# Down projection as bf16 64-row tiles between the two score steps of a cycle, attention outputs kept in DRAM, sixteen weight tile buffers

**Profile.** How to read it: one execution, slowest core, us unless ns; L and a number is a source line. 1 busy time by engine, 2 the same in 40 slices (tenths; PEclk the granted TensorE clock), 3 DMA queues, 4 the chain that set the end, 5 groups by cost and what they waited for, 6 DMA issues and landing times.

```text
span 1833.6 us, 34603 instructions; the slowest of 8 cores (1819.8 to 1833.6 us)
## 1 busy us (share of the span) xinstructions
PE 1631.4 (89%) x12315; PEld 594.0 (32%) x12380; DVE 777.2 (42%) x1000; ACT 1390.0 (76%) x1568; POOL 230.7 (13%) x335
## 2 busy tenths in 40 slices
PE   3777699995678987799999999999999999999988
PEld 1333345541123422222223422224322234222233
DVE  3416678744785768833112222123231213312233
ACT  2435578746788699899997699996799986899930
POOL 1110111120011001111211021120011210021011
PEclk9887899997899999999999999999899999999999
DMA  8943355368666555721200021030011210320037
GB/s 175 249 163 150 126 196 189 123 211 275 187 174 199 152 199 163 224 64 43 81 30 30 24 57 44 30 84 33 26 34 41 77 34 1 64 64 30 24 126 259
DMA packets 58605, 204.18 MB, mean 111 GB/s; under 512 B 8388, under 2 KB 14532, under 8 KB 56648
## 3 DMA queue, kind: packets, MB, share of 16 engines
q1 hardware_dynamic: 31384, 122.25, 21.2%
q0 software_dynamic: 27056, 79.71, 15.1%
HBM read 159.99 MB, written 41.94 MB: 110 GB/s over the span
## 4 chain that ended last, share of the span: by engine, by line
PE 70%; ACT 9%; DMA 7%; DVE 7%; issue 5%; SPq 0%; ACTq 0%; DVEq 0%; POOL 0%; POOLq 0%
PE pw L1237 14%; PE pw L1145 13%; PE pw L1221 12%; PE pw L1166 12%; ACT PTW L693 7%; PE pw L1175 5%; DMA twb<-wupT 4%; PE pw L1095 4%; PE pw L1083 3%; PE pw L1256 3%; PE pw L1071 3%; PE pt L1053 2%; DMA q_sc<-kst 2%; DVE stat L758 1%; ACT nbuf L597 1%
## 5 line engine op out<-in xcount | busy, mean ns | idle before, releaser
L693 ACT ACTIVATE PTW<-pw 128x1024 bf16<-128x1024 f32 x1024 | 1014.1, 1023 | 92.8 <-PE pw L1147 55.4
L1145 PE MATMUL pw<-attnT,ktg 64*128 64x512 bf16 x1024 | 399.0, 392 | 53.3 <-ACT PTW L693 51.5
L1147 PE MATMUL pw<-attnT,ktg 64*128 64x512 bf16 x1024 | 401.1, 394 | 0.0
L1166 PE MATMUL pw<-PTW,vg 128*32 128x512 bf16 x4096 | 322.8, 393 | 9.6 <-DVE rawb L932 9.6
L1237 PE MATMUL pw<-wdn,hT 128*128 128x512 fp8e4 x1024 | 282.9, 383 | 0.0
L1145 PEld LDWEIGHTS pw<-attnT,ktg 64*128 64x128 bf16 x1024 | 94.3, 93 | 465.5 <-issue 465.0
L1221 PE MATMUL pw<-xf,wup 128*128 128x512 bf16 x1000 | 220.4, 379 | 3.9 <-ACT hT L699 2.2
L1175 PE MATMUL pw<-PTW,ones_bf 128*32 128x512 bf16 x2048 | 203.3, 387 | 0.0
L523 POOL DMA_DIRECT2D recs<-denb x128 | 65.1, 515 | 729.0 <-DVE denb L934 728.8
L932 DVE COPY rawb<-pw 128x512 f32<-128x512 f32 x32 | 22.1, 691 | 296.0 <-PE pw L1166 296.0
L699 ACT ACTIVATE hT<-pw 128x512 bf16<-128x512 f32 x128 | 76.0, 597 | 85.2 <-PE pw L1221 85.1
(11 more groups left out here) (95 smaller groups left out, 1395.0 us busy)
## 6 DMA issues: line engine op xcount, KB each, us to landing
twb<-wupT SPq DMA_DIRECT2D x64, 512.0 KB, 5.1
twb<-wdnT SPq DMA_DIRECT2D x64, 512.0 KB, 4.7
xbuf<-x_rot SPq DMA_DIRECT2D x14, 2048.0 KB, 10.3
kt_sc<-kst POOLq DMA_DIRECT2D x16, 512.0 KB, 8.5
vp_sc<-vst POOLq DMA_DIRECT2D x16, 512.0 KB, 4.1
recs<-denb POOLq DMA_DIRECT2D x128, 64.0 KB, 2.0
twb<-x_rot SPq DMA_DIRECT2D x16, 512.0 KB, 3.7
y_sc<-twb POOLq DMA_DIRECT2D x16, 512.0 KB, 2.9
```

The source lines that it names most:

```text
L693: s.activation(PTW[n % NPT][:, :], pW[n % 2][:, :], AF.Exp, bias=0.0, scale=SCALE).then_inc(a_e, 1)
L1145: t.matmul(pW[n % 2][:, 0:QTS], ktg[0:64, kc * 128:(kc + 1) * 128], attnT[0:64, col:col + QTS], start=True, stop=True)
L1147: t.matmul(pW[n % 2][:, 512:512 + QTS], ktg[64:128, kc * 128:(kc + 1) * 128], attnT[64:128, col:col + QTS], start=True, stop=True).then_in ...
L1166: ins = t.matmul(pNum[quad * 32:quad * 32 + 32, 0:QTS], vg[:, kc * 128 + quad * 32:kc * 128 + quad * 32 + 32], PTW[n % NPT][:, hd * 512:hd ...
```

**Timings so far.**

| what | before |
|---|---|
| time, median of 3 runs | 1833.67 us (1832.43 to 1836.03) |
| time of the profiled execution | 1835.22 us |
| its span (slowest core) | 1833.6 us; all cores 1819.8 to 1833.6 us |
| TensorE busy | 1631.4 us, 89% |
| ScalarE busy | 1390.0 us, 76% |
| VectorE busy | 777.2 us, 42% |
| first and last exponential start | 416.9 and 1759.1 us |
| down-projection matmuls | 1,024, from 791.8 to 1760.9 us |
| DMA | 204.18 MB, 128 weight tile loads of 512 KB |
| chain that ended last | PE 70%, ACT 9%, DMA 7%, DVE 7%, issue 5% |

**Computes.**

```python
xn = layernorm(x)                                   # x: 2 x 8192 x 1024
# attention: 16 heads of 64; keys and values from a stride-2 convolution of xn (4096 rows)
att = softmax(q @ k.T / 8); out = att @ v           # per head
attn = out @ out_w.T + out_b
# ternary feed-forward
alpha = mean(abs(w)); w_t = sign(w) * (abs(w) > 0.5 * alpha)       # w_up: 4096x1024, w_down: 1024x4096
lin(x, w) = (x / (rms(x) + 1e-8)) @ w_t.T
h = gelu(lin(xn, w_up))
y = x + attn + lin(h, w_down)
```

**Change tried.** Down-projection weights become bf16 (`wdn_cols`), and each 128-row matmul becomes two 64-row matmuls whose partial sums go to two PSUM banks; VectorE adds both. They are issued between the two score steps of a cycle, and the values come after the second. Each group of 32 leaves its last cycle empty, and a group waits until the banks of the one before were read. Attention outputs are written over the queries in two buffers `qT` and stored to DRAM (`at_sc`), to be loaded again for the output projection. Weight tiles have sixteen buffers; 21 of the 64 tiles of the second pass are still there from the first and are not loaded again (8 of the up weights, 13 of the down weights). The sums of all 32 up-weight tiles are made in the front stage, where 24 were. The first up burst moves from cycle 66 to 109, the first down from 144 to 116, and the tile visits follow a pace worked out ahead.

```diff
-NFRONT = 24
-THR = (14, 94)
-UPC = (66, 233, 326, 419)
-DNC = ((144, 233), (237, 326), (330, 419), (423, 512))
-R1C = (36, 88, 255, 348)
...
+UPC = (109, 212, 312, 412)
...
+FRONT_SUMS = {("K", 5): {7: 1}, ("V", 5): {3: 1, 4: 1, 5: 1, 6: 1, 7: 1}, ("K", 6): {1: 1, 3: 1, 5: 1, 6: 1, 7: 1},
+              ("V", 6): {g: 1 for g in range(1, 8)}, ("K", 7): {g: 1 for g in range(1, 8)},
+              ("V", 7): {g: 1 for g in range(7)}}
...
+    for j in range(32):
+        add("A", 0, j, up_buf(j))
+    for j in range(8):
+        add("A", 1, j, down_buf(j))
+    for j in range(24, 32):
+        add("C", 0, j, up_buf(j), False)
+    for j in range(24):
+        add("C", 0, j, 3 + j % 8)
+    for j in range(8, 32):
+        add("A", 1, j, down_buf(j))
+    for j in range(19, 32):
+        add("C", 1, j, down_buf(j), False)
+    for j in range(19):
+        add("C", 1, j, j % 3)
+    return out
...
+VL = visit_order()
...
+NBURST = 45 + 32 + 32
+KEPT = TERN_NO[NBURST - 1]
+
+
+def pace():
+
+    out, c, room = {}, 0, 0.0
+    ev = {}
+    v = 32
+    while v < NBURST:
+        r = c % CPB
+        room += 1.80
+        if r == 0 and c > 0:
+            room -= 1.5
+        if r == 5 and c > CPB:
+            room -= 5.6
+        while v < NBURST and room > 0 and r != CPB - 1:
+            kind, wi, j, buf, load = VL[v]
+            out.setdefault(c, []).append(v)
+            room -= 1.3 if kind == "A" else 2.2
+            v += 1
+            if v == 40:
+                ev["thr0"] = c
+                room -= 3.0
+            if kind == "A" and wi == 1 and j == 31:
+                ev["thr1"] = c
+                room -= 9.0
+        c += 1
+    return out, ev
+
+
+VISITS, THR_AT = pace()
+
+
+def dn_bounds():
+
+    out = []
+    for lo, hi in DNC:
+        cuts = [lo + (hi - lo) * g // 8 for g in range(9)]
+        out += list(zip(cuts, cuts[1:]))
+    return out
...
+DNG = dn_bounds()
 
 
 def dn_slots(c):
 
     done = 0
-    for lo, hi in DNC:
-        done += 256 * min(max(c + 1 - lo, 0), hi - lo) // (hi - lo)
+    for lo, hi in DNG:
+        n = hi - lo - 1
+        done += 32 * min(max(c + 1 - lo, 0), n) // n
...
 def dn_groups(c):
 
     return range(dn_slots(c - 1) // 32, dn_slots(c) // 32)
+
...
+OUTC = {out_cycle(b): b for b in range(NBLK)}
+R1C = (THR_AT["thr1"] + 1, UPC[0] + 3, DNG[15][0] - 2, DNG[23][0] - 2)
+XFC = (R1C[0] + 2, UPC[0] + 13, R1C[2] + 2, R1C[3] + 2)
+THR = (THR_AT["thr0"] + 1, R1C[0] + 2)
+assert max(VISITS) < UPC[0]
...
+    qT = [sb(f"qT{i}", [128, NQ], BF16) for i in range(2)]
...
+    wdn_a = sb("wdn_a", [128, 7 * D], BF16)
...
+    attnF = sb("attnF", [128, 6 * NQ], BF16)
+    wdn_b = sb("wdn_b", [128, 25 * D], BF16)
+    tiles = twb + hb + [hacc, obc] + st_a
+    yt = [twb[2], tbx, hacc, hb[0]]
...
+            if c % (NQT * CPB) == 20 and 1 <= g < G - 1:
+                e.wait_ge(v_att, NQT * g)
+                e.dma_start(out=at_sc[(g - 1) * 128:g * 128, :], in_=qT[(g - 1) % 2][:, :]).then_inc(d_at, 16)
+                e.wait_ge(d_at, 16 * g)
+                load_q(g + 1)
...
         def gelu(u, fc):
             s.wait_ge(p_up, FG * u + fc + 1)
-            if fc == 0:
+            if fc == 0 and u == 0:
+                s.wait_ge(v_tern, KEPT)
+            if fc == 0 and u >= 1:
                 s.wait_ge(p_dn, 8 * u)
-            s.activation(hT[:, fc * QTS:(fc + 1) * QTS], pF[(40 * u + fc) % 2][:, 0:QTS], AF.Gelu).then_inc(a_g, 1)
+            s.activation(hT[:, fc * QTS:(fc + 1) * QTS], up_bank(fc)[:, 0:QTS], AF.Gelu).then_inc(a_g, 1)
...
             v.wait_ge(g_xo, t + 1)
-            v.scalar_tensor_tensor(xo[t % 2][:, half * 512:half * 512 + 512], pF[(40 * u + FG + r) % 2][:, 0:512],
-                                   r2t[:, 3 * QSUB + j:3 * QSUB + j + 1],
-                                   xo[t % 2][:, half * 512:half * 512 + 512],
-                                   ALU.mult, ALU.add).then_inc(v_y, 1)
-
-        for c in range(NPAIR + XC + 1):
+            rows = xo[t % 2][:, half * 512:half * 512 + 512]
+            r2 = r2t[:, 3 * QSUB + j:3 * QSUB + j + 1]
+            v.scalar_tensor_tensor(rows, pF[0][:, 0:512], r2, rows, ALU.mult, ALU.add).then_inc(v_y0, 1)
+            v.wait_ge(v_y0, i + 1)
+            v.scalar_tensor_tensor(rows, pF[1][:, 0:512], r2, rows, ALU.mult, ALU.add).then_inc(v_y, 1)
+
...
             i, fc = divmod(k, FG)
             u, r = divmod(i, 8)
             j, half = divmod(r, 2)
-            q = 40 * u + FG + r
             if fc == 0:
-                take_bank(q)
                 if i == 0:
                     t.wait_ge(v_tern, NTERN)
+                else:
+                    t.wait_ge(v_y, i)
                 if r == 0:
                     t.wait_ge(a_g, FG * (u + 1))
+                aux_free()
             col = fc * QTS + j * 128
-            ins = t.matmul(pF[q % 2][:, 0:512], hT[:, col:col + 128],
-                           wdn8[:, fc * D + half * 512:fc * D + half * 512 + 512],
-                           start=(fc == 0), stop=(fc == FG - 1))
+            for h in range(2):
+                ins = t.matmul(pF[h][:, 0:512], hT[h * 64:h * 64 + 64, col:col + 128],
+                               wdn_cols(fc, half * 512, half * 512 + 512, h * 64, h * 64 + 64),
+                               start=(fc == 0), stop=(fc == FG - 1))
             if fc == FG - 1:
                 ins.then_inc(p_dn, 1)
...
         scores(1)
         for c in range(NPAIR + 1):
             scores(2 * c + 2)
+            for k in range(dn_slots(c - 1), dn_slots(c)):
+                down(k)
+            scores(2 * c + 3)
             if c >= 1:
                 values(c - 1)
-            scores(2 * c + 3)
-            for k in range(dn_slots(c - 1), dn_slots(c)):
-                down(k)
```

More of the change, by code:

```diff
@@ L99 @@
[L99 to L102, removed]
+UPC = (109, 212, 312, 412)
+DNC = ((116, 212), (216, 312), (316, 412), (416, 513))
+FRONT_SUMS = {("K", 5): {7: 1}, ("V", 5): {3: 1, 4: 1, 5: 1, 6: 1, 7: 1}, ("K", 6): {1: 1, 3: 1, 5: 1, 6: 1, 7: 1},
+              ("V", 6): {g: 1 for g in range(1, 8)}, ("K", 7): {g: 1 for g in range(1, 8)},
+              ("V", 7): {g: 1 for g in range(7)}}
@@ new lines, in visit_order, with add, up_buf, down_buf @@
+def visit_order():
+    out = []
+    def add(kind, wi, j, buf, load=True):
+        out.append((kind, wi, j, buf, load))
+    def up_buf(j):
+        return 11 + j - 24 if 24 <= j < 29 else j % 3
+    def down_buf(j):
+        if j < 8:
+            return 3 + j
+        if j < 19:
+            return (0, 1, 2, 13, 14, 15)[(j - 8) % 6]
+        if j < 27:
+            return 3 + j - 19
+        return 11 + j - 27 if j < 29 else j % 3
+    for j in range(32):
[13 more added lines that the diff above has]
+    return out
@@ new lines @@
+VL = visit_order()
+ABS_NO = {v: 1 + sum(w[0] == "A" for w in VL[:v]) for v in range(len(VL)) if VL[v][0] == "A"}
+TERN_NO = {v: 1 + sum(w[0] == "C" for w in VL[:v]) for v in range(len(VL)) if VL[v][0] == "C"}
+LOAD_NO = [sum(w[3] == VL[v][3] and w[4] for w in VL[:v + 1]) for v in range(len(VL))]
+NBURST = 45 + 32 + 32
[24 more added lines that the diff above has]
+    return out, ev
@@ L115, in dn_groups, with out_cycle @@
     return range(dn_slots(c - 1) // 32, dn_slots(c) // 32)
+def out_cycle(blk):
+    c = CPB * (blk + 1) + 5
+    while any(len(dn_groups(k)) for k in range(c - 2, c + 2)):
+        c += 1
+    return c
+OUTC = {out_cycle(b): b for b in range(NBLK)}
[3 more added lines that the diff above has]
+assert max(VISITS) < UPC[0]
 def build_nc():
@@ L140, in build_nc @@
     y_sc = nc.dram_tensor("y_sc", [NQ, D], F32)
+    at_sc = nc.dram_tensor("at_sc", [6 * 128, NQ], BF16)
     es = ExitStack()
@@ L193, in build_nc @@
     vg = sb("vg", [128, KVG * 128], BF16)
-    attnT = sb("attnT", [128, G * NQ], BF16)
+    qT = [sb(f"qT{i}", [128, NQ], BF16) for i in range(2)]
     PTW = [sb(f"PTW{i}", [128, 1024], BF16) for i in range(NPT)]
-    rawb = sb("rawb", [128, QTS], F32)
-    denb = sb("denb", [128, QTS], F32)
+    rd = sb("rd", [128, 2 * QTS], F32)
+    rawb, denb = rd[:, 0:QTS], rd[:, QTS:2 * QTS]
+    recs = sb("recs", [128, QTS], F32)
+    hacc = sb("hacc", [128, 1024], F32)
+    obc = sb("obc", [128, D], F32)
+    scope_s = ExitStack()
+    st_a = [sb(f"st_a{i}", [128, WT], F32, scope_s) for i in range(3)]
+    scope_s.close()
+    wdn_a = sb("wdn_a", [128, 7 * D], BF16)
     twb = [sb(f"twb{i}", [128, WT], F32) for i in range(NTWB)]
+    scope_x = ExitStack()
+    tbx = sb("tbx", [128, 1024], F32, scope_x)
+    scope_x.close()
     tb = [sb(f"tb{i}", [128, WT], BF16) for i in range(2)]
+    scope_h = ExitStack()
+    hb = [sb(f"hb{i}", [128, WT], F32, scope_h) for i in range(8)]
+    scope_h.close()
     hT = sb("hT", [128, FG * QTS], BF16)
@@ L221, in build_nc, with att_cols, wdn_cols, squares_buf @@
           for i in range(3)] + [pW3]
+    def att_cols(dc, c):
+        return attnF[:, dc * NQ + c:dc * NQ + c + 128] if dc < 6 else qT[dc % 2][:, c:c + 128]
```

(171 more changed lines are left out.)

54 lines of the change are left out of this document (15 added, 39 removed).

**Estimate beforehand.** It took TensorE in the down stages and one early attention wait as the bounds, with the exponentials limiting next. 1834 - 38 (down cycles) - 24 (wait) + 10 (given back) = 1782 us, range 1764 to 1815.

**Outcome.** The kernel now needs 3.6% less time.

| what | before | after |
|---|---|---|
| time, median | 1833.67 us (3 runs, 1832.43 to 1836.03) | 1766.92 us (4 runs, 1765.33 to 1771.14) |
| span of the profiled execution (slowest core) | 1833.6 us | 1769.4 us (its time 1771.14 us) |
| TensorE busy | 1631.4 us | 1565.8 us |
| ScalarE busy | 1390.0 us | 1354.3 us |
| VectorE busy | 777.2 us | 801.4 us |

The ratio to before is 0.9638, 95% interval 0.9614 to 0.9662: 3.6% faster. It lies in the forecast range of 1764 to 1815 us, 15 us under the forecast 1782 us.

What follows compares the result with a forecast made beforehand.

Steps and rivals of the forecast that it cites:

- the prediction's other two terms: Outside the down cycles: 24 us gained from TensorE's wait for the up weights' sum, and 10 us given back.
- Two changes of shape go, and TensorE's cycle becomes 1.94 us.: Down stages: two of four tile-shape changes, 0.104 us each, go; TensorE's cycle falls from 2.16 to about 1.94 us.
- a pair runs side by side: Down steps: the two 64-row halves run side by side, as the score pair does.
- The exponentials then become the limit, with twice 1.023 = 2.05 us a cycle, and 38 us are gained.: Down cycles: ScalarE becomes the limit at 2.05 us; its 5% lost time over some 760 us gives 38 us.
- TensorE's wait of 24 us for the sum of the up weights' magnitudes goes nearly whole.: Early attention: nearly all of one 23.8 us TensorE wait goes, as all 32 tiles are summed in the front stage.
- 10 us are given back.: 10 us lost to extra front-stage sums, dense early tile traffic, block sums behind late tiles, and groups waiting for PSUM reads.
- the named causes: Eight more VectorE sums, dense first-hundred-cycle traffic, block sums queued behind late tiles, 32 groups awaiting two PSUM reads; 10 us together.
- The attention stores and the halved reloads are off the path.: Attention outputs stored to DRAM and fewer weight tile reloads: claimed off the path, with no term in the sum.
- The rival with unhidden weight loads of the pairs: Down slots cost 0.1 us more, adding 0.09 us a cycle, "356 times 32 us"; about 1850 us; chance of slower 0.10.

**Why the prediction was right in direction and range, and missed in two terms.**

The main cause of the measured gain is two changes of TensorE's tile shape fewer in each cycle that holds down steps. With the down steps as 64-row pairs next to the 64-row score steps a cycle with three down steps takes 1.95 us instead of 2.16. With the 128-row down step put back alone the kernel took 1832.3 us (ratio 0.9986 to before), and with only the order of the cycle put back it stayed at 1766.5 and 1768.0 us. So it is neither the order nor the bf16 weights. The first of these runs also bounds all the rest of the change together: its interval, 0.9968 to 1.0004, leaves it at most 6 us, where the prediction's other two terms made 14. The Trainium skill, "TensorEngine Tiling (Array Packing)", section "Key Properties", states that changing the tiling mode drains the engine. The traces agree in that each change costs time, 0.104 us beyond the 0.216 us slot. They also show that behind a change the weight load starts together with its matmul, and 0.22 us ahead of it where the shape stays.

*Two changes of shape go, and TensorE's cycle becomes 1.94 us.* Right: 1.95 us for a cycle with three down steps, 1.94 on average. That a pair runs side by side was right too: three pairs take 0.65 us, three slots.

*The exponentials then become the limit, with twice 1.023 = 2.05 us a cycle, and 38 us are gained.* This step failed. The duration of one exponential was taken for the pace of many. In a stretch without down steps of the kernel before 23 exponentials take 21.46 us, 0.93 us apart, so ScalarE's limit is 1.86 us a cycle. TensorE stayed the limit at its own 1.94 us: in 100 us of a down stage it waited for ScalarE 1.5 us in all, though ScalarE was busy for 99.3 of them. The gain per cycle was 0.19 us instead of 0.11. From cycle 144 to the end that made 67 us. The same slip was in reading ScalarE's idle time: it was idle 5% of the time before, and a cycle could still become 9% shorter, because exponentials closer together overlap instead of leaving gaps. The kernel before even showed it: 169 exponentials of 1.023 us are 172.9 us, more than the 171.5 us in which they were busy.

*TensorE's wait of 24 us for the sum of the up weights' magnitudes goes nearly whole.* Wrong: it fell from 21.4 to 14.8 us (median of the cores). All 32 sums stand in VectorE's program for the front stage, but that is their place and not their time: the last of them is made 26 us after the first exponential has begun, while the DMA engines are busy 0.97 to 0.99 of the time and VectorE waits for the tiles. And the consumer was moved forward as well, from cycle 12 to cycle 5. Nor would it have paid to remove the wait: with the sum taken over 24 tiles the wait vanished, 21.2 us appeared where TensorE waits for VectorE to read the first block's sums, and the kernel took 1766.0 us. With half of each of 24 tiles loaded it took 1758.2 and 1762.9 us, so the loads are one part of the lateness; how the rest is divided between the remaining full DMA queues and VectorE's own work wasn't tried.

*10 us are given back.* Nearly right in size: 9.3 us are won by cycle 66 (6.6 of them are the shorter wait) and 1.8 us are left at cycle 144, so 7.5 us are given back between, around the second threshold and the first burst. Which of the named causes took them isn't shown. The waits of the 32 groups for both banks are not visible as a term of their own: down cycles take 1.94 us on average with them.

*The attention stores and the halved reloads are off the path.* For the reloads this is shown: with all 21 loads put back the kernel took 1767.9 us. For the attention outputs through DRAM it is only what the trace suggests (the part after the last exponential is 75.4 us before, 75.2 after).

The sum was thus -38 - 24 + 10 = -52 us, and the measured one, by the same terms, about -67 - 9 + 7.5 = -68.5: one term 29 us too small, one 15 us too large. The forecast missed the time by only 15 us because these two errors have opposite signs, and that is luck. The rival with unhidden weight loads of the pairs didn't come: three pairs take 0.65 us, and their loads start 0.22 us ahead. Its "356 times 32 us" should have read 32 us in all.

**What to carry to other kernels.**

Count the changes of tile shape in a loop of mixed matmuls, and give neighbours the same shape: here a 128-row matmul split into a concurrent 64-row pair cost no extra slot, and saved 0.1 us on either side. Take an engine's limit from the distance of its starts in a saturated stretch, never from the mean duration of one instruction. A wait is worth its length only if nothing else that is equally late stands behind it: look at what the engine it waits for has still to do before the next meeting point.

**What the runs showed of the hardware.**

- Exponentials over 128x1024 last 1.023 us but start 0.93 us apart when nothing holds them.
- fp8 or bf16 as moving data made no difference to a 128-row matmul of 512 columns: 0.216 us a slot (three in 0.82 us, the last modelled with 0.39) in both.
- TensorE's granted clock fell to the lower of its two levels (0.50 of full speed, 1.2 GHz) while it waited for the sum. The window 450 to 460 us of the kernel before, in the columns as above:

```profile
450.00:460.00 10.00, 0.00 (x0) 0.00 (x0) 5.02 (x5) 0.00 (x0) 0.00 (x0) 0.50 0.94 324
```
